# An attention layer and a feed-forward layer in one kernel: weights cast to bf16 in DRAM ahead of use, and work moved between the stages

**Trace summary.** The page is one execution under the profiler, slowest core; times in us unless marked ns, Lnnn a source line. Parts: engine busy times, 40 slices in busy tenths (PEclk is TensorE's granted clock), DMA queues, the critical chain, the costliest instruction groups (busy, mean ns, idle before and its releaser), DMA issues.

```text
span 1807.6 us, 28034 instructions; the slowest of 8 cores (1793.3 to 1807.6 us)
## 1 busy us (share of the span) xinstructions
PE 1616.2 (89%) x9143; PEld 791.5 (44%) x9143; DVE 811.4 (45%) x1676; ACT 684.2 (38%) x1336; POOL 131.7 (7%) x165
## 2 busy tenths in 40 slices
PE   3989999999899999845099999999999999999998
PEld 2445454455454545422044444444444444444443
DVE  1045455555554555644043452543526344263442
ACT  2335555555555555422032331423315232241421
POOL 1011111111111111201000000000000000000000
PEclk8989999999999999977599999999999999999999
DMA  9622222222222211494921111011110110101101
GB/s 144 122 81 65 63 71 71 71 71 69 69 70 59 66 47 60 105 169 129 172 83 47 47 47 70 24 47 59 36 70 24 59 58 24 70 24 47 47 1 47
DMA packets 76589, 122.42 MB, mean 68 GB/s; under 512 B 36896, under 2 KB 46624, under 8 KB 75424
## 3 DMA queue, kind: packets, MB, share of 16 engines
q1 hardware_dynamic: 62384, 88.39, 14.9%
q0 software_dynamic: 14064, 32.25, 11.6%
HBM read 110.92 MB, written 41.94 MB: 85 GB/s over the span
## 4 chain that ended last, share of the span: by engine, by line
PE 76%; DVE 8%; DMA 6%; issue 5%; ACT 4%; DVEq 0%; SPq 0%; ACTq 0%; POOL 0%; POOLq 0%
PE ps L567 24%; PE ps L557 23%; PE ps L335 11%; PE ps L354 6%; DMA x1fm<-M 4%; PE ps L346 2%; ACT L895 2%; PE ps L323 2%; DVE M L688 1%; DMA M<-x1fm 1%; PE ps L442 1%; PE ps L439 1%; DVE M L712 1%; DVE M L702 1%; DVE M L585 1%
## 5 line engine op out<-in xcount | busy, mean ns | idle before, releaser
L557 PE MATMUL ps<-M 128*128 128x512 bf16 x2048 | 446.2, 380 | 49.6 <-DMA M<-x1fm 45.9
L567 PE MATMUL ps<-M 128*128 128x512 bf16 x2048 | 443.3, 379 | 0.0
L557 PEld LDWEIGHTS ps<-M 128*128 128x128 bf16 x2048 | 200.2, 98 | 294.2 <-issue 55.5
L796 DVE SCALAR_TENSOR_TENSOR M<-M,ps 128x512 bf16<-128x512 bf16 x256 | 190.5, 747 | 297.8 <-ACT M L943 291.1
L567 PEld LDWEIGHTS ps<-M 128*128 128x128 bf16 x2048 | 200.4, 98 | 241.6
L335 PE MATMUL ps<-M 128*128 128x512 bf16 x1024 | 247.5, 388 | 13.2 <-DVE M L585 12.8
L943 ACT ACTIVATE M<-ps,M 128x512 bf16<-128x512 f32 x256 | 174.3, 687 | 220.4 <-DVE M L796 175.9
L323 PE MATMUL ps<-M 128*128 128x128 bf16 (+1 forms) x1139 | 94.4, 228 | 91.7 <-DVE M L702 57.4
L765 DVE TENSOR_TENSOR M<-ps,M 128x512 f32<-128x512 f32 x64 | 41.2, 686 | 242.6 <-PE ps L567 241.5
L335 PEld LDWEIGHTS ps<-M 128*128 128x128 bf16 x1024 | 97.5, 101 | 116.7 <-issue 22.4
L354 PE MATMUL ps<-M 128*128 128x512 bf16 x512 | 131.8, 405 | 7.6 <-DVE M L717 4.2
(11 more groups left out here) (112 smaller groups left out, 1404.0 us busy)
## 6 DMA issues: line engine op xcount, KB each, us to landing
M<-x SPq DMA_DIRECT2D x32, 512.0 KB, 3.8
x1tm<-M SPq DMA_DIRECT2D x32, 512.0 KB, 3.5
M<-w POOLq DMA_DIRECT2D x8, 2048.0 KB, 38.6
M<-x1tm SPq DMA_DIRECT2D x32, 512.0 KB, 3.3
y<-M SPq DMA_DIRECT2D x32, 512.0 KB, 2.6
x1fm<-M SPq DMA_DIRECT2D x32, 256.0 KB, 2.7
M<-x1fm SPq DMA_DIRECT2D x8, 1024.0 KB, 5.5
M<-x POOLq DMA_DIRECT2D x24, 256.0 KB, 4.0
```

The lines of the kernel that those rows point to most:

```text
L557: i_ = t.matmul(HB[g % 4], W1v(dc * 4096 + fc * 128, 128), XF(c % 2, dc * CF, CF), start=dc == 0, stop=dc == 7)
L567: i_ = t.matmul(YB[n % 2][dh], ACTB(fc * CF + tt * 128, 128), W2C(fc * 1024 + dh * 512, 512), start=fc == 0, stop=fc == 31)
L796: v.scalar_tensor_tensor(TB(g % 2), SINB(g % 2), COEF(fc), HB[g % 4], ALU.mult, ALU.add).then_inc(s_hs, 1)
```

**Old kernel.**

| what | us |
|---|---|
| time, median of 3 runs (lowest, highest) | 1806.24 (1804.99, 1809.26) |
| the profiled execution's own time | 1809.15 |
| its span on the slowest core (core 5; the cores lie between 1793.3 and 1807.6) | 1807.6 |
| TensorE busy | 1616.2 (89%) |
| VectorE busy, ScalarE busy, GpSimd busy | 811.4 (45%), 684.2 (38%), 131.7 (7%) |
| attention loop begins, first feed-forward matmul | 88.4, 907.9 |
| TensorE busy from 400 to 700 us | 279.1 of 300 |
| TensorE busy from 764 to 784, 784 to 813, 863 to 908 us | 13.2 of 20, 10.7 of 29, 0.1 of 45 |
| TensorE busy from 1100 to 1807 us | 695.5 of 707 |
| mean granted TensorE clock, all cores | 0.959 to 0.966 |

**Computes.**

```python
# x: [16, 2048, 1024] fp32; H=4 heads, K=V=256, M=64 slots
q = swish(x @ Wq); k = swish(x @ Wk); v = x @ Wv          # per head
f = log_sigmoid(x @ Wf) / 8;  s = 1 - exp(f)
def step(hk, hv):                                           # along the 2048 tokens
    hk = hk * exp(f) + k (outer) s
    p  = softmax(scale * q . hk)
    hv = hv * exp(f) + s (outer) v
    o  = p . hv
o = o * rsqrt(mean(o*o) + 1e-5) * g_norm_w
x1 = layernorm(x + o @ Wo)
hidden = x1 @ W1 + b1                                       # W1: [1024, 4096]
quantum = cos(theta)*w_real + sin(theta)*w_imag
act = relu(hidden + quantum * w_imag * sin(theta + 0.1*hidden) * 0.1)
y = layernorm(x1 + act @ W2 + b2)                           # W2: [4096, 1024]
```

**Patch.**

- W1 and W2 are cast by 32 transfers from DRAM to DRAM (w1b, w2b, bf16) in iterations 1 to 16 of the loop, two in each. W1 is then loaded at n = 28 from w1b in 8 transfers, and all of W2 from w2b after the last Wo product (before: its first quarter at n = 28). The SBUF places of W2, the activations and the two token buffers of the feed-forward part are changed so that the latter lie in what is free at n = 28.
- The first two chunks of feed-forward tokens are loaded at n = 28 and no longer after the last store of x1fm.
- The output matmuls of unit n-1 are issued as four of 128 rows and then four of 64 rows, where they alternated; the matmuls for the scores W alternate between the two halves of the rows.
- On TensorE the transposes of unit n-3 stand right after the output matmuls. On VectorE their eviction to x1f stands ahead of the hk update and no longer behind the softmax work; half of the layer-norm statistics moves from the end of iteration n to the beginning of n+1.
- At the start the theta rows are no longer ahead of the first token transposes; the gate matmuls of the first four units have a bank each; q and k go through four banks and no longer two; Wq, Wk and Wv are loaded in two halves of columns each.

```diff
+    w1b_h = nc.dram_tensor("w1b", [D, DFF], BF16, kind="Internal")
+    w2b_h = nc.dram_tensor("w2b", [DFF, D], BF16, kind="Internal")
-    at.update({"w1": 0, "w2": 32768, "act": 65536, "xf0": 81920, "xf1": 86016, "sin": 98816,
+    at.update({"w1": 0, "xf0": 32768, "xf1": 36864, "w2": 40960, "act": 73728, "sin": 98816,
+    ZB = [PS[i][:, 0:256] for i in (6, 7, 2, 3)]
+    QB = [PS[i][:, 0:512] for i in (0, 1, 4, 5)]
@@ sync @@
+                if n == NU - 4:
+                    e.wait_ge(s_z, NU)
+                    e.wait_ge(s_v, 2 * NU)
+                    for c in range(2):
+                        for i in range(2):
+                            ge(e, s_sf[i], 16 * 2 * (c + 1))
+                        e.dma_start(out=XF(c, 0, 4096)..., in_=x1fm_h...).then_inc(s_xf[c], 16)
-            for i in range(2):
-                e.wait_ge(s_sf[i], 16 * (NU // 2))
-            e.wait_ge(s_o, NU)
-            for c in range(2):
-                e.dma_start(out=XF(c, 0, 4096)..., in_=x1fm_h...).then_inc(s_xf[c], 16)
@@ gpsimd @@
+            def load_half(name, h_, i, s):
+                e.dma_start(out=vb(name, 0, 8192).rearrange("p (dc f) -> p dc f", dc=8)[:, :, i * 512:(i + 1) * 512],
+                            in_=h_.ap().rearrange("(dc p) f -> p dc f", p=128)[:, :, i * 512:(i + 1) * 512]).then_inc(s, 16)
+            def to_bf16(out_h, in_h, i, s):
+                r = in_h.shape[0] // 16
+                e.dma_start(out=out_h.ap()[i * r:(i + 1) * r, :].rearrange("r (a f) -> (r a) f", f=1024),
+                            in_=in_h.ap()[i * r:(i + 1) * r, :].rearrange("r (a f) -> (r a) f", f=1024)).then_inc(s, 16)
-                    for g in range(4):
-                        e.dma_start(out=W1v(g * 8192, 8192)..., in_=w1_h.ap()[g * 256:(g + 1) * 256, :]...)
-                    e.wait_ge(s_z, NU)
-                    e.dma_start(out=W2C(0, 8192)..., in_=w2_h.ap()[0:1024, :]...)
+                    e.wait_ge(s_pre1, 16 * 16)
+                    for dc in range(8):
+                        e.dma_start(out=W1v(dc * 4096, 4096), in_=w1b_h.ap()[dc * 128:(dc + 1) * 128, :],
+                                    max_dma_last_dim=1024).then_inc(s_w1[dc // 2], 16)
+                if 1 <= n <= 16:
+                    if n <= 8:
+                        to_bf16(w1b_h, w1_h, 2 * n - 2, s_pre1)
+                        to_bf16(w1b_h, w1_h, 2 * n - 1, s_pre1)
+                    else:
+                        to_bf16(w2b_h, w2_h, 2 * n - 18, s_pre2)
+                        to_bf16(w2b_h, w2_h, 2 * n - 17, s_pre2)
-            for gi in range(1, 4):
-                if gi == 1:
-                    e.wait_ge(s_a, 2 * NU)
+            e.wait_ge(s_a, 2 * NU)
+            e.wait_ge(s_pre2, 16 * 16)
+            for gi in range(4):
                 e.dma_start(out=W2C(gi * 8192, 8192)...,
-                            in_=w2_h...
+                            in_=w2b_h...
@@ tensor, the start @@
-            t.wait_ge(s_theta, 1)
-            for i in range(3):
-                transpose(PS[i][0:128, 0:32], trow(8 + i), ...)
-                ge(t, s_enb, m - 1)
-                ge(t, s_eb, m - 1)
-                gate(m, bank)
-                t.wait_ge(s_G, m + 1)
-                cumsum(m, bank)
+                gate(m, ZB[m])
             for i in range(16):
-                t.wait_ge(s_wq if i < 8 else s_wk, 16) if i % 8 == 0 else None
-                ge(t, s_silu, i - 1)
-                qk(0, i, PS[i % 2][:, 0:512])
+                if i % 4 == 0:
+                    t.wait_ge((s_wq if i < 8 else s_wk)[i // 4 % 2], 16)
+                ge(t, s_silu, i - 3)
+                qk(0, i, QB[i % 4])
+                if i < 4:
+                    t.wait_ge(s_G, i + 1)
+                    cumsum(ZB[i], vf("xt", i * 256, 256))
@@ tensor, the loop @@
-                    for g in range(2):
+                    for p in range(2):
+                        for g in range(2):
+                            i_ = t.matmul(PS[2 + g][:, p * 256:(p + 1) * 256], wtm(m, (2 * g + p) * 128, 128),
+                                          v_u(m, (2 * p + g) * 256, 256), start=p == 0, stop=p == 1 and m % UPS == 0)
+                    if m % UPS:
                         for p in range(2):
-                            i_ = t.matmul(out, wtm(m, (2 * g + p) * 128, 128), v_u(m, h * 256, 256), ...)
-                            if m % UPS:
-                                i_ = t.matmul(out, pt2t(m, p * 128, 128, 64 * g, 64 * g + 64),
+                            for g in range(2):
+                                i_ = t.matmul(PS[2 + g][:, p * 256:(p + 1) * 256], pt2t(m, p * 128, 128, 64 * g, 64 * g + 64),
                                               hvb(m, p * 256, 256, 64 * g, 64 * g + 64), start=False, stop=p == 1)
+                m = n - 3                       # moved here from behind the logits
+                if 0 <= m < NU:
+                    ...
+                    ge(t, s_xfm, min(n + 8, NU))
+                    for dc in range(8):
+                        i_ = transpose(PB[5][:, dc * 128:(dc + 1) * 128], x1b(m, dc * 128, 128), IDB, dc == 0, dc == 7)
+                    i_.then_inc(s_x1T, 1)
-                    for g in range(2):
-                        for p in range(2):
+                    for p in range(2):
+                        for g in range(2):
                             i_ = t.matmul(PS[4 + 2 * g][:, p * 128:(p + 1) * 128],
@@ vector, the loop: moved ahead of the hk update @@
+                m2 = n - 2
+                if 0 <= m2 < NU:
+                    v.bn_stats(col(C_ST + 6, 6), XS(m2 % 4)[:, 512:1024]).then_inc(s_bn, 1)
+                    ...
+                m3 = n - 3
+                if 0 <= m3 < NU:
+                    v.wait_ge(s_x1T, m3 + 1)
+                    if m3 >= 2:
+                        v.wait_ge(s_sf[m3 % 2], 16 * (m3 // 2))
+                    v.tensor_copy(x1f(m3), PB[5][:, :]).then_inc(s_x1f, 1)
```

More of the change, by code:

```diff
@@ L142, in build_program @@
         s_xbp, s_xb = [sem("xb_first"), sem("xb_second")], [sem("xb_load0"), sem("xb_load1")]
-        s_wf, s_wq, s_wk, s_wv = sem("wf_load"), sem("wq_load"), sem("wk_load"), sem("wv_load")
+        s_wf = sem("wf_load")
+        s_wq, s_wk, s_wv = ([sem("%s_load%d" % (w, i)) for i in range(2)] for w in ("wq", "wk", "wv"))
+        s_pre1, s_pre2 = sem("w1_to_bf16"), sem("w2_to_bf16")
         s_stg = [sem("wo_stage%d" % i) for i in range(4)]
@@ L202, in _ @@
                 e.dma_start(out=trow(i), in_=h_.ap().rearrange("(r p) -> r p", p=128)).then_inc(s_rows, 16)
-            e.wait_ge(s_wv, 16)
+            e.wait_ge(s_wv[1], 16)
+            e.wait_ge(s_ef, 4)
             for i in range(8):
@@ L213, in _ @@
             for n in range(NU + 3):
+                if n == NU - 4:
[4 more added lines that the diff above has]
+                            ge(e, s_sf[i], 16 * 2 * (c + 1))
+                        e.dma_start(out=XF(c, 0, 4096).rearrange("p (dc t) -> p dc t", dc=8),
+                                    in_=x1fm_h.ap().rearrange("(dc p) n -> p dc n", p=128)[
+                                        :, :, c * CF:(c + 1) * CF]).then_inc(s_xf[c], 16)
                 m = n + 1
@@ L241, in _ @@
                 e.dma_start(out=XS(n), in_=x1tm_h.ap()[n * 128:(n + 1) * 128, :]).then_inc(s_xt[n], 16)
+            for i in range(2):
+                e.wait_ge(s_sf[i], 16 * (NU // 2))
             for c in range(NCF):
@@ L274, in _ @@
             load_xb4(0)
[L275 to L278, removed]
+            e.dma_start(out=vb("wf", 0, 2048).rearrange("p (dc f) -> p dc f", dc=8),
+                        in_=wf_h.ap().rearrange("(dc p) f -> p dc f", p=128)).then_inc(s_wf, 16)
+            for name, h_, s in (("wq", wq_h, s_wq), ("wk", wk_h, s_wk), ("wv", wv_h, s_wv)):
+                for i in range(2):
+                    load_half(name, h_, i, s[i])
             load_xb4(1)
@@ L312, in _ @@
                     e.tensor_copy(x1b(m, 0, 1024), XS(m % 4)).then_inc(s_x1b, 1)
-            for gi in range(1, 4):
-                if gi == 1:
-                    e.wait_ge(s_a, 2 * NU)
+            e.wait_ge(s_a, 2 * NU)
+            e.wait_ge(s_pre2, 16 * 16)
+            for gi in range(4):
                 e.dma_start(out=W2C(gi * 8192, 8192).rearrange("p (fc d) -> p fc d", fc=8),
-                            in_=w2_h.ap()[gi * 1024:(gi + 1) * 1024, :].rearrange(
+                            in_=w2b_h.ap()[gi * 1024:(gi + 1) * 1024, :].rearrange(
                                 "(fc p) d -> p fc d", p=128)).then_inc(s_w2[gi], 16)
@@ L347, in gate, with cumsum @@
                 i_.then_inc(s_z, 1)
-            def cumsum(m, bank):
-                t.matmul(bank, TRI, vf("g", 0, 256), start=True, stop=True).then_inc(s_bs, 1)
+            def cumsum(bank, g):
+                t.matmul(bank, TRI, g, start=True, stop=True).then_inc(s_bs, 1)
             def wo_half(m, hf, bank):
@@ L367, in _ @@
             for m in range(4):
```

(124 more changed lines are left out.)

12 lines of the change are left out of this document (removed).

**Predicted.** Transfers were taken to bound the stretch between attention loop and feed-forward part, TensorE the loop. 1806 us less 57 there, 42 in the loop and 5 at the start gave 1702 us, range 1675 to 1742.

**Effect.** The edit saved 6.6% of the run time.

The kernel now takes 1688.26 us (median) against 1807.75 us for the kernel before on the same chip: 0.9337 of the time, 95% interval 0.9319 to 0.9356, about 120 us less. The two medians count one slow execution of each kernel (1901.14 and 1833.27 us), which the ratio leaves out. The prediction was 1702 us. In the profiled execution the slowest core's span is 1684.1 us (all cores: 1680.8 to 1684.1 us).

A forecast was written before the change was run, and what follows sets the result against it.

The forecast's parts named there:

- 57, 42 and 5 us: Forecast savings between attention loop and feed-forward part, in the loop, and at the start, in that order.
- The turn: Between loop and feed-forward: transfers bind; the last 45 us of idling go nearly whole, plus 10 to 15, about 57 us.
- its three terms: In the loop: x1fm eviction some 15 us, moved statistics perhaps 6, output matmul order 21; together about 42 us.
- 10 to 15 us for the unit that stood on an x1fm store: Before feed-forward: about a third of the 49.26 us chain is stall, counted as 10 to 15 us saved.
- The casts in DRAM: First half of the loop: 32 casting transfers on the queue that also brings tokens; the sum charges nothing for them.
- The strongest way against the forecast: Loop: casts delay token loads and x1 stores 7 us in 16 units, W1 reload still stalls; 1826 us; slower 0.04.
- The order of the output matmuls: Loop: four grouped pairs cost about 1.05 us instead of 1.7, saving 0.65 us in each of 32 units, 21 us.
- The earlier eviction of the x1 transposes: Loop: moving the x1fm eviction earlier gives back some 15 us of TensorE's waiting outside the 18.5 us piece.
- The layer-norm statistics: Loop: moving them gives back perhaps 6 of the 12.8 us that TensorE waits on the token eviction.
- The start: Start: 21.8 us of waiting for theta rows fall away, but weight loads run nearly until used; 5 us counted.

**Why the prediction was right, and where its terms were off.**

The prediction was 1702 us (1675 to 1742) from 1806 us; the kernel took 1688 us, about 120 us less than before where 104 us had been forecast.

**The main cause: in the turn from attention to feed-forward TensorE no longer waits for transfers, and this stage is 61.7 us of the 120; the loop over the units of 128 tokens gives 46.1 us, the start 9.1 us.** In the turn TensorE's idle time went from 95.4 to 37.5 us. The prediction had 57, 42 and 5 us. The three stages came out in this order and near these sizes. The turn was read rightly. In the loop the sum came near by luck: of its three terms one was right, one far too high and one far too low. TensorE in the loop, medians over the cores, with one part of the change undone at a time:

| kernel | loop, us | TensorE busy | TensorE idle |
|---|---|---|---|
| before | 661.1 | 608.3 | 51.7 |
| after | 615.0 | 581.9 | 33.0 |
| output matmuls alternating again | 635.8 | 602.2 | 32.9 |
| layer-norm statistics ahead of the token eviction again | 637.5 | 589.7 | 47.8 |
| x1 transposes and their eviction late again | 618.0 | 580.3 | 37.1 |

**The turn: right.** Before, the first feed-forward tokens queued behind the weights that were being read as fp32, and TensorE idled from 863 to 908 us. With the early token load alone taken out of the changed kernel the time went from 1688.3 to 1727.3 us; with the weights alone read as fp32 again it went to 1710.3 us. In the stage itself these are 36.5 and 20.9 us, 57.4 of the 61.7 us. The prediction's 10 to 15 us for the unit that stood on an x1fm store (the layer-norm result on its way to DRAM) agree with the two traces: VectorE waited 10.7 to 14.9 us for that store in one piece, and the interval between units 30 and 31 went from 31.0 to 17.1 us. Undoing the casts alone costs more than that, 22 us, and stretches this interval to 38.0 us. The early token loads then stand among the same slow transfers, and VectorE's wait for the store stands ahead of an update that TensorE needs; which of the two it is was not shown.

**The casts in DRAM: right that they are nearly free.** The strongest way against the forecast was that they hold up the token loads and stores and cost 7 us in each of 16 units. They do hold up the loads: a load of 512 KB of tokens landed after 10.5 us with the casts and after 3.8 us without. But no time is lost by it, since no engine waits for these loads in the iterations with casts: the regular unit takes 21.8 us in the iterations with casts and without, and a kernel without the casts had a loop of 614.7 us against 615.0 us. The transfer engines had room: their busy share over the loop was 0.25 before and 0.49 after.

**The order of the output matmuls: right, 21 us forecast.** It was worked out from the pace of matmuls of the same size elsewhere in the same trace, 1.05 us for the eight of a unit where the trace after has 0.91 us, since the four of 64 rows run in pairs on the two halves of the rows. The pairs were not forecast. Alternating again costs 20.8 us in the loop and 24.7 us in all. All of it is busy time of TensorE (20.3 us), none is idle time.

**The earlier eviction of the x1 transposes: wrong.** The prediction took 15 us from the time that TensorE had waited for it (19.0 us in the loop). With the transposes and the eviction back where they were, that wait is back too, 18.9 us, and the loop is only 3.0 us longer (the whole 6.5 us in the median core of the traces). The time of a wait was taken for its worth, without asking what stands next in TensorE's order: the hv update comes at its own time, and TensorE waits 18.2 us for it in the changed kernel, 5.4 us in the one with the late eviction.

**The layer-norm statistics: wrong in size, by nearly four times.** The forecast was 6 us; putting the three instructions back lengthens the loop by 22.5 us. They happen to make up for the eviction: 20.8, 22.5 and 3.0 us are 46.3 us, and the loop gained 46.1, where the forecast had 21, 6 and 15. The statistics stood between the last addition of a unit and the eviction of the token transposes. At the change from unit 3 to unit 4 TensorE stood 3.0 us with them and 1.5 us without between its last Wo matmul and its next q matmul; over the loop its waits on that eviction were 12.8 us (the q and k matmuls of every fourth unit) and 6.3 us (the transposes in the others) before, the same with the statistics put back, and 3.9 us in all after. The prediction had counted half of the first and nothing of the second. The difference of 15.2 us is the idle time that came back with the statistics, 14.8 us. The other 7.8 us are longer busy time for the same matmuls, and there the clock shows. The kernel before, chain of waits at the change from unit 3 to unit 4:
```profile
187.73 3.52 PE ps L335 x8
```
Granted clock in that place (us of the stretch, busy us of PE, PEld, DVE, ACT, POOL, then the clock, DMA share, GB/s):
```profile
184.80:187.70 2.90, 0.80 (x15) 0.62 (x13) 2.51 (x6) 0.00 (x0) 0.59 (x1) 1.00 0.50 119
187.70:191.20 3.50, 3.47 (x10) 1.34 (x11) 0.81 (x2) 0.00 (x0) 0.00 (x0) 0.52 0.33 61
191.20:197.00 5.80, 5.80 (x40) 2.88 (x38) 0.29 (x1) 4.23 (x8) 0.00 (x0) 1.00 0.01 3
```
TensorE was busy 0.80 of 2.90 us, and then eight matmuls took 3.52 us at a granted clock of 0.52, the lower level of 1.2 GHz; the next stretch is back at 1.00, the level of 2.4 GHz. In the changed kernel eight such matmuls take 1.89 us at the same place. With the statistics put back the granted clock fell to 0.5 in four to seven places of the loop, depending on the core, where the changed kernel has one or two, and the q and k matmuls were busy 216.9 us in the loop against 211.2 us, 5.7 of the 7.8 us.

**The start: right that the loads bound it, low in size.** The prediction gave 5 us since the loads run until the weights are used. Loading the first weights whole gives back 8.2 of the 9.1 us, so nearly all of the gain is the halves, and about 1 us is left for the theta rows, which TensorE had waited 21.8 us for, and for the added banks. On the same core TensorE waits 7.0 us for Wq with whole loads and 2.0 us with halves, and the first eight q matmuls then took 3.57 us at a granted clock of 0.50, against 1.89 us at 1.00. In the median core 5.5 of the 8.2 us are the later first q matmul and 2.7 us longer matmuls behind it. This rests on one execution with whole loads.

**To carry to other kernels.**

When an engine that is the bottleneck waits for something, look at what stands next in its order before the wait is counted as a gain: here a wait of 19 us was worth 3, as it mostly moved to the next line, and taking 15 of another 19 us away was worth 22, as nothing else held the engine there and the clock had fallen behind some of the waits. Weights needed at a change of stage are cheaply brought to their final type in DRAM while the transfer engines have room, and small transfers that the next stage needs first are to be issued ahead of the large ones. Matmuls with different numbers of rows are to be grouped, and those of half the rows put in turn on the two halves.

**What the runs showed of the hardware.**

With the layer-norm statistics put back ahead of the token eviction, two of eight cores began the feed-forward part at another granted clock than the rest. Core 6:
```profile
800.00:850.00 50.00, 43.33 (x167) 18.39 (x171) 20.93 (x42) 16.17 (x24) 4.56 (x5) 0.80 0.81 232
850.00:900.00 50.00, 49.65 (x188) 20.77 (x191) 18.66 (x35) 12.15 (x18) 0.00 (x0) 0.81 0.08 23
...
950.00:1000.00 50.00, 49.72 (x208) 21.62 (x211) 29.22 (x59) 22.26 (x32) 0.00 (x0) 0.90 0.06 22
```
Core 0, the same kernel and execution:
```profile
850.00:900.00 50.00, 49.74 (x228) 22.70 (x232) 18.38 (x34) 10.66 (x17) 0.00 (x0) 1.00 0.16 55
```
188 matmuls in 50 us against 228, for some 150 us: their feed-forward part took 927.5 us against 899.5 us, and so cores 6 and 7 ended about 24 us behind the last of the others (1734.9 and 1734.0 us against 1703.2 to 1711.3 us). In two other executions of this kernel it was cores 0 and 1 and cores 4 and 5. A granted clock of 0.81 lies between the two levels of the stretches above. The Trainium skill, "TensorE: Matmul & The Clock Gate", Seeing it yourself, tells of a peak-current limiter that takes a whole die to 13/16 of the clock once three of its cores run dense matmuls. 0.81 is that fraction, but here two cores of a die had it and the other two not, and in the changed kernel all eight had a granted clock of 1.00 from 800 to 1600 us. An execution with the first weights loaded whole may be a case of it on a whole die: its four cores took 1718.8 to 1719.8 us at a mean granted clock of 0.963 or 0.964, the others 1690.2 to 1692.2 us at 0.979 to 0.981, but no trace of it is kept. What sets it off, and why it came in three of four executions of the kernel with the statistics put back, stays open.
